# Softmax lines scanned once each way, with the carries applied by masked passes, bank by bank

### What is the reference?

```python
q, k, v = (x @ Wq), (x @ Wk), (x @ Wv)           # each n x 8 heads x 16
scores = einsum('ehd,ehd->eh', q[row], k[col]) / sqrt(16)
smax = segment_max(scores, col)
exp  = exp(scores - smax[col])
ssum = segment_sum(exp, col)
out  = segment_sum(v[row] * (exp / (ssum[col] + 1e-8))[..., None], col)
x1   = layernorm(x + out @ Wo + bo) * g1 + b1
ffn  = gelu(x1 @ Wf1 + bf1) @ Wf2 + bf2
y    = layernorm(x1 + ffn) * g2 + b2
```

### What does the change do?

GpSimd's two bias adds go; VectorE adds the same biases in ten pieces, one beside each of the first ten groups of the first pass. Behind the tenth group VectorE makes one more scan over the flags of the line, whose result `in_first` is 1 up to the end of the first segment of each line. Between the passes the forward maximum is scanned once, bank by bank as TensorE turns the banks, with no carry from the line before; a fused add, maximum and reduction takes what the backward carry needs, both carries go over the line ends together, and one masked pass adds the forward carry to the first segment. The backward scan is done once with its carry as its start, a bank at a time, each followed by its subtraction, and the exponential and the turning back follow bank by bank from the last bank on. The sums' two scans become seven bank scans inside the first body of the second pass, two per group, and one masked pass inside the second body. The turning of the maxima moves into the first body, that of the sums into the second.

```diff
+        line_ends_at = sb("line_ends", [P, 4])
+        line_ends = line_ends_at[:, 0:3]
...
+        pen_first = onehot[:, :, :].rearrange("p a b -> p (a b)")[:, 0:LINE // 2].bitcast(BF16)
+        first_total = line_ends_at[:, 3:4]
...
-        carry = sb("carry", [P, 1])
+        carry = sb("carry", [P, 2])
+        in_first = sb("in_first", [P, LINE], BF16)
...
+        LINE_SCANS = 2 * LB + 2
+        TURN_SUMS_AT = UNROLL - LB
+
+        def over_second_pass(eng, body, halfway):
+
+            for k in range(2):
+                for j in range(UNROLL):
+                    body(k, j, k == 0)
+            for lo, hi in ((2, HALFWAY), (HALFWAY, BODIES)):
+                with eng.Fori(lo, hi) as k:
+                    for j in range(UNROLL):
+                        body(k, j, False)
+                if hi == HALFWAY:
+                    halfway()
...
-            pool.wait_ge(sem("params_ready"), 6)
-            pool.tensor_tensor(h[:, :, :], h[:, :, :], rows[:, 0:1, :].to_broadcast([P, NW, D]), ALU.add).then_inc(sem("biases_in"), 1)
-            pool.tensor_tensor(x[:, :, :], x[:, :, :], rows[:, 5:6, :].to_broadcast([P, NW, D]), ALU.add).then_inc(sem("biases_in"), 1)
...
+            def add_biases(j):
+
+                of, row = (h, 0) if j < RING else (x, 5)
+                ws = slice(j % RING * (NW // RING), (j % RING + 1) * (NW // RING))
+                step(v.tensor_tensor(of[:, ws, :], of[:, ws, :], rows[:, row:row + 1, :].to_broadcast([P, NW // RING, D]), ALU.add))
+
...
+                if first:
+                    add_biases(j)
                 if first and j == LB + 2:
                     node_rows()
                     line_joints()
+                    step(v.tensor_tensor_scan(in_first[:, :], keep[:, 0:LINE], node_of_ps[:, 0:1].to_broadcast([P, LINE]), 1.0, ALU.mult, ALU.bypass))
...
+            v.wait_ge(sem("a_turned"), NG + 1)
+            step(v.tensor_scalar(pen_first, in_first[:, :], -NONE, NONE, ALU.mult, ALU.add))
+
+            def in_bank(b):
+                return slice(b * BANK, (b + 1) * BANK)
+
+            for b in range(LB):
+                c = in_bank(b)
+                v.wait_ge(sem("lines_turned"), LB + b + 1)
+                if b:
+                    v.wait_ge(sem("l_scan"), b)
+                v.tensor_tensor_scan(line_a[:, c], pen[:, c], ps[:, c], line_a[:, b * BANK - 1:b * BANK] if b else NONE, ALU.add, ALU.max).then_inc(sem("l_scan"), 1)
+            settle()
+            v.wait_ge(sem("l_scan"), LB)
+            v.tensor_tensor_reduce(line_b, line_a, pen_first, 1.0, NONE, ALU.add, ALU.max, first_total).then_inc(sem("l_scan"), 1)
+
+            v.wait_ge(sem("row_mm"), 1)
+            for row, at in ((row_in, B7), (row_in_back, B7 + P)):
+                v.tensor_copy(as_heads(row[:, 0:P]), by_head(ps[0:1, at:at + P])).then_inc(sem("row_v"), 1)
+            v.wait_ge(sem("row_v"), 2)
+            v.tensor_tensor_scan(row_out[:, 1:P + 1], through_pen[:, 0:P], row_in[:, 0:P], NONE, ALU.add, ALU.max).then_inc(sem("row_v"), 1)
+            v.tensor_tensor_scan(row_back[:, 0:P][:, ::-1], back_pen[:, 0:P][:, ::-1], row_in_back[:, 0:P][:, ::-1], NONE, ALU.add, ALU.max).then_inc(sem("row_v"), 1)
+            v.wait_ge(sem("row_v"), 4)
+            v.tensor_tensor(by_head(row_carry), as_heads(row_out[:, 0:P]), as_heads(joined_pen[:, 0:P]), ALU.add).then_inc(sem("row_v"), 1)
+            v.tensor_tensor(by_head(row_carry_back), as_heads(row_back[:, 1:P + 1]), as_heads(joined_pen[:, 1:P + 1]), ALU.add).then_inc(sem("row_v"), 1)
+            v.wait_ge(sem("carry_mm"), 1)
+            v.tensor_copy(carry[:, :], ps[:, B7 + 2 * P:B7 + 2 * P + 2]).then_inc(sem("carry_out"), 1)
+            v.wait_ge(sem("carry_out"), 1)
+            v.wait_ge(sem("l_scan"), LB + 1)
+            v.scalar_tensor_tensor(line_a, pen_first, carry[:, 0:1], line_a, ALU.add, ALU.max).then_inc(sem("l_scan"), 1)
+            v.wait_ge(sem("l_scan"), LB + 2)
+            for n_, b in enumerate(reversed(range(LB))):
+                c = in_bank(b)
+                v.tensor_tensor_scan(line_b[:, c][:, ::-1], pen[:, b * BANK + 1:(b + 1) * BANK + 1][:, ::-1], line_a[:, c][:, ::-1],
+                                     line_b[:, (b + 1) * BANK:(b + 1) * BANK + 1] if n_ else carry[:, 1:2], ALU.add, ALU.max).then_inc(sem("l_scan"), 1)
+                v.wait_ge(sem("l_scan"), LB + 3 + n_)
+                v.tensor_tensor(line_a[:, c], ps[:, c], line_b[:, c], ALU.subtract).then_inc(sem("l_less"), 1)
+            step(v.memset(row_out[:, 0:1], 0.0))
+
+            def sum_lines(b):
+                c = in_bank(b)
+                if b:
+                    v.wait_ge(sem("l_scan"), LINE_SCANS + b)
+                v.tensor_tensor_scan(line_a[:, c], keep[:, c], line_a[:, c], line_a[:, b * BANK - 1:b * BANK] if b else 0.0, ALU.mult, ALU.add).then_inc(sem("l_scan"), 1)
+
+            def sums_by_row():
+                settle()
+                v.wait_ge(sem("row_mm"), 2)
                 v.tensor_copy(as_heads(row_in[:, 0:P]), by_head(ps[0:1, B7:B7 + P])).then_inc(sem("row_v"), 1)
...
-            scan_lines(line_a, pen[:, 0:LINE], scores, NONE, ALU.add, ALU.max, sem("l_scan"))
-            carry_over(0, lambda: v.tensor_tensor_scan(row_out[:, 1:P + 1], through_pen[:, 0:P], row_in[:, 0:P], NONE, ALU.add, ALU.max),
-                       lambda o: v.tensor_tensor(o, as_heads(row_out[:, 0:P]), as_heads(joined_pen[:, 0:P]), ALU.add))
-            scan_lines(line_a, pen[:, 0:LINE], scores, carry[:, 0:1], ALU.add, ALU.max, sem("l_scan"))
-            v.wait_ge(sem("l_scan"), 2)
-
-            scan_lines(line_b[:, ::-1], back_pens, line_a[:, ::-1], NONE, ALU.add, ALU.max, sem("l_scan"))
-            carry_over(1, lambda: v.tensor_tensor_scan(row_back[:, 0:P][:, ::-1], back_pen[:, 0:P][:, ::-1], row_in[:, 0:P][:, ::-1], NONE, ALU.add, ALU.max),
-                       lambda o: v.tensor_tensor(o, as_heads(row_back[:, 1:P + 1]), as_heads(joined_pen[:, 1:P + 1]), ALU.add))
-            scan_lines(line_b[:, ::-1], back_pens, line_a[:, ::-1], carry[:, 0:1], ALU.add, ALU.max, sem("l_scan"))
-            v.wait_ge(sem("l_scan"), 4)
-            for b in range(LB):
-                c = slice(b * BANK, (b + 1) * BANK)
-                v.tensor_tensor(line_a[:, c], ps[:, c], line_b[:, c], ALU.subtract).then_inc(sem("l_less"), 1)
-
-            step(v.memset(row_out[:, 0:1], 0.0))
-            v.wait_ge(sem("l_exp"), LB)
-            scan_lines(score[:, :], keep[:, 0:LINE], line_a, 0.0, ALU.mult, ALU.add, sem("l_scan"))
-            settle()
-            carry_over(2, lambda: v.tensor_tensor_scan(row_out[:, 1:P + 1], through[:, 0:P], row_in[:, 0:P], 0.0, ALU.mult, ALU.add),
-                       lambda o: v.tensor_tensor(o, as_heads(row_out[:, 0:P]), as_heads(joined[:, 0:P]), ALU.mult))
-
-            v.wait_ge(sem("lines_turned"), 2 * LB + LB)
-            scan_lines(line_b, keep[:, 0:LINE], line_a, carry[:, 0:1], ALU.mult, ALU.add, sem("l_scan"))
+                v.wait_ge(sem("row_v"), 7)
+                v.tensor_tensor_scan(row_out[:, 1:P + 1], through[:, 0:P], row_in[:, 0:P], 0.0, ALU.mult, ALU.add).then_inc(sem("row_v"), 1)
+                v.wait_ge(sem("row_v"), 8)
+                v.tensor_tensor(by_head(row_carry), as_heads(row_out[:, 0:P]), as_heads(joined[:, 0:P]), ALU.mult).then_inc(sem("row_v"), 1)
+
+            def carry_sums():
+                v.wait_ge(sem("carry_mm"), 2)
+                v.tensor_copy(carry[:, 0:1], ps[:, B7 + P:B7 + P + 1]).then_inc(sem("carry_out"), 1)
+                v.wait_ge(sem("carry_out"), 2)
+                v.wait_ge(sem("l_scan"), LINE_SCANS + LB)
+                v.scalar_tensor_tensor(line_a, in_first[:, :], carry[:, 0:1], line_a, ALU.mult, ALU.add).then_inc(sem("l_scan"), 1)
+
...
+                if first:
+                    for b in range(2 * j, min(2 * j + 2, LB)):
+                        sum_lines(b)
+                    if j == UNROLL - 1:
+                        sums_by_row()
+                if isinstance(k, int) and k == 1 and j == 2:
+                    carry_sums()
...
-            over_groups(v, weigh, node_factors)
+            over_second_pass(v, weigh, node_factors)
...
+            def beside_second_pass(k, j):
+
+                if k == 0 and j < LB:
+                    if j:
+                        pe.wait_ge(sem("m_by_slot"), j)
+                    turn_bank(line_b, j, B7, sem("lines_turned"))
+                if k == 0 and j == LB:
+                    pe.wait_ge(sem("m_by_slot"), LB)
+                    pe.wait_ge(sem("l_scan"), LINE_SCANS + LB)
+                    pe.matmul(ps[0:1, B7:B7 + P], line_a[:, LINE - 1:LINE], ident[:, :], start=True, stop=True).then_inc(sem("row_mm"), 1)
+                if k == 1 and j == 0:
+                    pe.wait_ge(sem("row_v"), 9)
+                    pe.matmul(ps[:, B7 + P:B7 + P + 1], row_carry[:, 0:P], ones[0:1, 0:1], start=True, stop=True).then_inc(sem("carry_mm"), 1)
```

(113 more changed lines are left out.)

### What does the profiler show before the change?

The page is one execution under the profiler, slowest core; times in us unless marked ns, Lnnn a source line. Parts: engine busy times, 40 slices in busy tenths (PEclk is TensorE's granted clock), DMA queues, the critical chain, the costliest instruction groups (busy, mean ns, idle before and its releaser), DMA issues.

```text
span 2098.9 us, 40566 instructions
## 1 busy us (share of the span) xinstructions
PE 1646.9 (78%) x11849; PEld 1479.2 (70%) x11850; DVE 1445.9 (69%) x2965; ACT 532.7 (25%) x1085; POOL 882.8 (42%) x890
## 2 busy tenths in 40 slices
PE   4554799996577788877844868859988988899886
PEld 2333688885466777777734867559988888888885
DVE  5755688857566655566579887487767777667774
ACT  1234333334211111111102676530011111111112
POOL 1000000001777777777722640100007777777773
PEclk9855799998789999999976998879999999999998
DMA  3112455532555555555521775004434444434442
GB/s 86 63 52 79 161 166 171 170 113 71 150 152 166 163 163 162 157 165 165 161 64 41 228 206 154 1 1 126 142 110 122 120 118 120 115 111 120 116 116 70
DMA packets 291216, 259.14 MB, mean 123 GB/s; under 512 B 34039, under 2 KB 270358, under 8 KB 290854
## 3 DMA queue, kind: packets, MB, share of 16 engines
q1 hardware_dynamic: 256742, 173.57, 27.3%
q0 software_dynamic: 34368, 84.21, 14.7%
HBM read 187.46 MB, written 70.19 MB: 123 GB/s over the span
## 4 chain that ended last, share of the span: by engine, by line
PE 54%; DVE 15%; issue 13%; POOL 12%; ACT 3%; DMA 2%; DVEq 0%; POOLq 0%; SPq 0%; ACTq 0%
POOL gath L671 11%; PE ps L2016 11%; PE ps L1925 6%; PE ps L1947 6%; PE ps L2127 5%; PE ps L1868 5%; PE ps L2031 4%; PE ps L1749 4%; PE ps L2138 3%; DVE onehot L1071 2%; DVE onehot L800 1%; DVE scratch L1291 1%; DMA gath<-h_rows,idx_stage 1%; PE ps L2153 1%; PE ps L2106 1%
## 5 line engine op out<-in xcount | busy, mean ns | idle before, releaser
L671 POOL DMA_INDIRECT gath<-qv_rows,idx_stage x420 | 405.4, 965 | 635.9 <-DMA qv_rows<-qkv 508.3
L671 POOL DMA_INDIRECT gath<-h_rows,idx_stage x385 | 377.2, 980 | 341.2 <-DMA h_rows<-h 224.2
L2138 PE MATMUL ps<-h,scratch 128*128 128x128 f32 x2750 | 328.4, 281 | 4.3 <-DVE scratch L1490 3.8
L2138 PEld LDWEIGHTS ps<-h,scratch 128*128 128x128 f32 x2750 | 324.2, 198 | 5.4 <-DVE scratch L1490 4.8
L800 DVE TENSOR_SCALAR onehot<-iota_node,dloc 128x128 f32<-128x128 f32 x1124 | 261.9, 311 | 16.6 <-PE ps L1868 14.9
L2016 PE MATMUL ps<-qkv,scratch 128*128 128x256 f32 x1000 | 255.4, 411 | 0.0
L1490 DVE TENSOR_TENSOR scratch<-score,ps 128x3200 f32<-128x3200 f32 x55 | 191.7, 3487 | 91.5 <-PE ps L2153 88.1
L2016 PEld LDWEIGHTS ps<-qkv,scratch 128*128 128x128 f32 x1000 | 204.4, 212 | 29.0
L1253 DVE TENSOR_TENSOR hT<-ps,gath 128x512 f32<-128x512 f32 x110 | 75.8, 689 | 190.1 <-PE ps L2031 174.0
L1613 ACT ACTIVATE qkv<-ps 128x800 uint16 x152 | 127.2, 837 | 267.1 <-PE ps L1947 267.1
L1636 ACT ACTIVATE hT<-ps 128x512 f32<-128x512 f32 x111 | 66.3, 597 | 416.5 <-PE ps L1749 416.5
(11 more groups left out here) (312 smaller groups left out, 2263.9 us busy)
## 6 DMA issues: line engine op xcount, KB each, us to landing
gath<-sums_rows SPq DMA_DIRECT2D x200, 200.0 KB, 2.8
sums_rows<-qkv SPq DMA_DIRECT2D x152, 200.0 KB, 1.9
v_park<-gath SPq DMA_DIRECT2D x110, 256.0 KB, 3.3
gath<-v_park SPq DMA_DIRECT2D x110, 256.0 KB, 3.3
gath<-in_edge_attr SPq DMA_DIRECT2D x440, 64.0 KB
gath<-qv_rows,idx_stage POOLq DMA_INDIRECT x420
gath<-h_rows,idx_stage POOLq DMA_INDIRECT x385
score<-edge_src SPq DMA_DIRECT2D x55, 64.0 KB, 2.9
```

What stands on the lines that cost most here:

```text
L671: pool.indirect_dma_start(gath[:, i, 0:width], None, table[:, :], bass.IndirectOffsetOnAxis(ap=idx_stage[:, j // RING, i:i + 1], axis=0)). ...
L2138: i = pe.matmul(ps[:, B7:B7 + D], sel_home[home][:, b * P:(b + 1) * P], h[:, b, :], start=b == 0, stop=b == NW - 1)
```

### How fast was the old version?

| what | before |
|---|---|
| time, median of 3 runs | 2100.21 us (2099.79 to 2100.69) |
| the profiled execution's own time; its span | 2100.49 us; 2098.9 us |
| busy: TensorE, VectorE, ScalarE, GpSimd | 1646.9, 1445.9, 532.7, 882.8 us |
| between the passes, 1070 to 1145 us: TensorE, VectorE busy of 75 us | 32.65, 63.44 us |
| the same stretch: mean granted TensorE clock | 0.70 |

### What did the forecast say?

It took VectorE to set the time between the passes, with VectorE and TensorE nearly full in the second pass's first bodies. 27 less 12, plus 12 less 9, gave 18 us gained: 2082 us, in 8 of 10 cases 2072 to 2092.

### Faster or slower?

New time over old: 1.0027, so close to no change.

| | before | after |
|---|---|---|
| median time | 2100.69 us (2096.80 to 2108.51, 11 runs) | 2107.30 us (2102.90 to 2110.41, 11 runs) |
| ratio, with its 95% interval | | 1.0027 (1.0015 to 1.0039) |
| span of the profiled execution | 2098.9 us | 2104.3 us |
| begin of the work between the passes | 1078.87 us | 1074.08 us |
| begin of the second pass (its first selection matrix) | 1146.43 us | 1118.74 us |

The kernel became slower by 0.27%. The second pass begins 27.7 us earlier, and ends 8.8 us later; its first two bodies take twice as long.

The account below looks back on a forecast made before the run.

Parts of the forecast that it names:

- 27 us gained between the passes: Between the passes: two full scans stay instead of six, so the second pass begins at about 1119 us, 27 us gained.
- without GpSimd's adds 12 us less: First pass: GpSimd's two adds hold up four VectorE selection matrices and TensorE waits 12.06 us; without them 12 us go.
- the mask's scan costs 7.6 us in full: First pass, behind the last step of the line joints: the mask-making scan has TensorE idle behind it, costing 7.6 us.
- the 1 us forecast: First pass: the bias pieces on VectorE fall mostly into its waits for gathers and cost 1 us.
- gives back 12 us, 10 for the work and 2 for late fetches: Second pass, first two bodies: the sums' scan, masked pass and turning give back 10 us, later fetching 2 us more.
- The way to be slower that was named: Fused reduction and masked passes several times slower, late sums delaying factors: TensorE idle 45 us more, 2127 us; slower: 0.03.
- priced at 2 us: Second pass: the node's sums are fetched later, nearly as late as the factors need them, costing 2 us more.

### Why was the prediction wrong?

**Forecast: 27 us gained between the passes, with the second pass beginning at 1119 us.** The parts were right, the sum was 4 us too high, and the agreement of the start (1118.74 us) is partly luck. The forecast held the start of this stretch where it was and counted the first pass apart. Measured from its own start, the stretch went from 67.6 to 44.7 us, 22.9 us less; the other 4.8 us came from the first pass. No single part is far off: the banked forward scan ended about 1 us later than counted, the fused reduction (3.89 us), the carries and the masked pass (3.95 us) took 11.8 us for 11, the backward scans with their subtractions 13.5 us for 12, and the last exponential and turning 4.1 us for 3.

**Forecast: without GpSimd's adds 12 us less.** The mechanism was right, and the size somewhat low. With the adds moved alone the kernel before took 2087.8 us for 2102.8 (ratio 0.9934), and from the held-up matrices to the end of the first pass it took 15.0 us less (14.6 for 29.5). The first of four selection matrices had taken 13.76 us beside adds of 6.44 and 6.93 us; without them all four take 0.9. The 12 us were TensorE's wait alone. Behind it, with a granted clock of 0.51, the lower of the two levels (1.2 GHz), twelve matmuls took 5.02 us where twelve of the same form had taken 2.76 ahead of it. The Trainium skill ("SBUF — State Buffer", "Who interferes with whom") says that GpSimd and a VectorE instruction in a two-port mode, which tensor_scalar can enter, share a pair of ports which one of them holds for a whole instruction, the other fully blocked. A stall as long as both adds together (13.4 us) agrees with it; why the matrix, whose record begins 0.36 us ahead of the first add's, was the one to wait is not shown.

**Forecast: the mask's scan costs 7.6 us in full.** Right within 2 us: it took 7.62 us, alone, the next matrix came 6.4 us later than before (599.45 for 593.04 us), and the first pass ended 5.9 us later than with the bias adds moved alone (1074.08 for 1068.21). The ten bias pieces took 0.8 us each; with them alone the last selection of the first pass began 1.0 us later than in the kernel before with only its second body written out (1042.01 for 1040.99), near the 1 us forecast and within what two traces differ by.

**Forecast: the sums' work, moved into the first two bodies of the second pass, gives back 12 us, 10 for the work and 2 for late fetches.** This is the step that failed, and with it the sign: it gave back 36.5 us. The two bodies went from 33.3 to 66.6 us, and the whole second pass from 147.4 to 183.9. The scan of 7.6 us and the pass of 4 already come to more than the 10, so nothing was left for the turning of the sums, which was to be in it. And the work was added up by engine, as if the engines of a full body only had to be given more; that worked for the first body (5 us more). In the second body the moved work made a ring of waits. ScalarE, which works in order, had the copy of a turned bank ahead of the next odd group's selection matrix; TensorE turned that bank behind one group and needed the matrix for the next. A pair of groups took 6.8 us where 2.2 us had been the pace. With ScalarE's matrices made two groups ahead, and nothing else changed, the seven groups took 17.2 us for 27.5 and the kernel 2097.6 us for 2107.3.

**The main cause of the measured outcome** is the moving of the sums into the second pass. With the sums' scans and masked pass put back between the passes, and both turnings where the kernel before had them, the changed kernel took 2088.5 us (ratio to before 0.9931, against 1.0027): between the passes the sums cost 13.1 us, in the second pass 32.6. How the 33.3 us by which the first two bodies grew are made up can be read by setting one kernel against the next, as an estimate, since the parts may not simply add:

| part | us | read from |
|---|---|---|
| the order on ScalarE | 10.3 | seven groups 27.5, with the matrices made ahead 17.2 |
| the turning itself, in a full body | 8.3 | these seven groups 17.2, without any turning 8.9 |
| the slow register load of TensorE | 4.1 | two bodies 56.3, with the store out of its way 52.2 |
| the first body, with VectorE busy for 94% of it | 5.1 | 25.0 for 19.9 |
| what is left: the carry and the masked pass | 5.5 | no run of its own |

In the last part VectorE waited 5.6 us for the carry and then kept TensorE waiting 2.3 us during the masked pass.

**The way to be slower that was named** was another: that the fused reduction and the masked passes would take several times their estimate and the late sums hold up the factors. They took 3.9 us each, and in the change the factors waited for no fetch.

**What was also left out of the forecast: bounds behind the gain.** The sum took every microsecond won ahead of the second pass to be kept. Without the turning of the sums the two bodies were 18.6 us shorter than in the change, but the kernel only 12 (2095.4 us): the factors waited 8.4 us for GpSimd's fetch of the sums, whose last transfer was issued at 1243.22 us. The fetches, each with its store, run one after the other, there in 54 us for the maxima and 46 for the sums, and the change had started them later though the pass began earlier (the store of the maxima at 1142.65 us for 1133.02). That they come nearly too late had been seen, but it was priced at 2 us.

**The single scans gave nothing by themselves.** The changed kernel with the sums put back (2088.5 us) is no faster than the kernel before with only the bias adds moved (2087.8 us). Set side by side, the work between the passes took 57.5 us for 69.0, 11.5 less. But the mask's scan made the first pass end 6.1 us later, and the second pass took 5.6 us longer (151.3 for 145.7), with a hole of 5.5 us in it where TensorE's register load fell into GpSimd's store of the sums.

**A cause that was tried and fell.** The second body was written out as straight-line code for the change. Alone, in the kernel before, this left the second pass at 147.2 us for 147.4. The Trainium skill ("Runtime: NRT & Kernel Launch", "Instruction fetch mechanics") says that instructions are fetched ahead in sequence, and that a taken branch to a target outside the two pages held is what makes an engine wait for them; that the straight body cost nothing agrees.

### What carries over to other kernels?

Before moving work into a stage where engines are full, write down for each in-order engine what stands ahead of what, and look for a ring: a result that must cross to another engine and back before the next group can go on costs the whole round trip, however idle the engines look. Put the hand-off's consumer behind the work that the next groups need. A start won earlier is worth only as much as the next bound allows, so read when the transfers and fetches of that stage end. Charge a trick with all that it needs elsewhere: the mask for the single scans cost half of what they gave. And where one instruction takes many times its usual length, look at what the engine beside it was doing: here 15 us lay in two adds on GpSimd.

### What was not expected of the hardware?

TensorE's register loads, which read twenty column numbers, took 1.36 us nearly always (the median of 66 in each trace). In the second pass they were longer when they fell between the issue and the landing of a 1.79 MB store from GpSimd's queue: 4.07 us in the kernel before, 4.54 and 3.97 in the change, up to 5.73 in the others. With the store held back past one such load, it took 1.36 us again. A hole put down to "issue" in front of TensorE can be such a load. In the first pass one or two loads of a trace took 1.8 to 1.9 us; what slowed these was not looked into.

After a hole TensorE also runs slower for some groups. In the changed kernel it had stood idle for 5.5 us when eight matmuls took 2.07 us at 1150.10 us, with a granted clock of 0.50 from 1150.0 to 1152.1; eight of the same size took 1.06 us at 1172.14 us, with a granted clock of 1.00. These are the two levels, 1.2 and 2.4 GHz. Over the whole second body the clock was 0.84 where it was 1.00 before.
